# Row statistics of the last feed-forward phase taken by ScalarE sums in place of VectorE's statistics instruction

### Which function is being tuned?

```python
def _layernorm(x, axis=-1, eps=1e-05):
    m = jnp.mean(x, axis=axis, keepdims=True)
    v = jnp.var(x, axis=axis, keepdims=True)
    return (x - m) / jnp.sqrt(v + eps)

def bit_linear(x, w, b):
    gamma_x = jnp.clip(jnp.max(jnp.abs(x), axis=-1, keepdims=True), 1e-05, None)
    scale_x = 127.0 / gamma_x
    x_dq = jnp.clip(jnp.round(x * scale_x), -128.0, 127.0) / scale_x
    ...
    return jnp.einsum('bsd,hd->bsh', x_ste, w_ste) + b
...
gate = jax.nn.silu(bit_linear(x, gate_w, gate_b))      # 512 -> 2048
val = bit_linear(x, val_w, val_b)
return bit_linear(gate * val, out_w, out_b)            # 2048 -> 512
...
x = x + _L1_ffn_ref(_layernorm(x, axis=-1), ...)
```

### What was edited?

For tiles 2 to 15 of the last phase VectorE's two statistics instructions are gone. ScalarE instead passes over x twice with a running sum: once as it is (`sum_x`) and once squared, with minus the mean as bias (`square_x`). GpSimd makes minus the mean from the first sum (`centre_x`) and 1/std and the bias from the second (`rstd_of_sums`), with one more small operation than before. In tile n, `sum_x(n + 3)` stands after the quantising passes and ahead of the rounding of h; `square_x(n + 3)` stands between the rounding of h and the second half of hq. Both write a scratch tile `x_passed` that nothing reads. Tiles 0 and 1 keep VectorE's statistics. (Left out of the diff: four semaphores that the first feed-forward phase, which does not use them, no longer allocates.)

```diff
@@ -761,6 +761,8 @@
     xq = t.sb("xq", [P, D], BF16)
     xqTs = [t.sb(f"xqT{i}", [P, KC, P], BF16) for i in range(1 + crossbar)]
     nbias = t.sb("nbias", [P, 1]) if crossbar else None
+    x_sum, x_centre, x_squares, x_passed = (t.sb("x_sum", [P, 1]), t.sb("x_centre", [P, 1]), t.sb("x_squares", [P, 1]),
+                                            t.sb("x_passed", [P, D], BF16)) if skew else (None,) * 4
     stats_moments = t.sb("stats", [P, 8])
     stats, moments = stats_moments[:, 0:6], stats_moments[:, 6:8]
     var, rstd = t.sb("var", [P, 1]), t.sb("rstd", [P, 1])
...
@@ -786,6 +788,7 @@
     lny = t.sems("lny", "stats mom var rstd yn" + (" nb" if crossbar else "")) if not biased else None
     hs = t.sems("h", "max top step inv dq hq_f hq" + (" prod silu" if biased else "") + (" hq1" if crossbar else ""))
     res_ready = t.sem("res_ready") if biased else None
+    x_added, x_centred, x_squared = (t.sem("x_added"), t.sem("x_centred"), t.sem("x_squared")) if skew else (None,) * 3
     stored, storedT = t.sem("stored"), t.sem("storedT") if not biased else None
 
     x_t = src.rearrange("(t p) n -> t p n", p=P)
...
@@ -1158,6 +1161,22 @@
                 act.wait_ge(full["ynT"], row)
             act.activation(yn[:, :], y[:, :], ACT.Identity, bias=y_nbias[:, :], scale=y_rstd[:, :]).then_inc(lny["yn"], 1)
 
+        def sum_x(n):
+
+            act.wait_ge(loaded["x"], 16 * (n + 1))
+            if n > 2:
+                act.wait_ge(x_centred, n - 2)
+                act.wait_ge(x_squared, n - 2)
+            act.activation(x_passed[:, :], x_ln[:, :], ACT.Identity, accum_out=x_sum[:, :]).then_inc(x_added, 1)
+
+        def square_x(n):
+
+            act.wait_ge(x_centred, n - 1)
+            act.wait_ge(x_added, n - 1)
+            if n > 2:
+                act.wait_ge(ln["nb"], n)
+            act.activation(x_passed[:, :], x_ln[:, :], ACT.Square, bias=x_centre[:, :], accum_out=x_squares[:, :]).then_inc(x_squared, 1)
+
         def crossbar_tile(n, k, between):
             front, mid, late, _, prep = parts(k)
             if front:
...
@@ -1173,6 +1192,9 @@
                         act.activation(hid(gate, half_no), halves(area[2 * half_no]), ACT.Silu, scale=x_dq[:, 0:1]).then_inc(done["gate"], 1)
                     if half_no == 0 and between is not None:
                         between()
+                    if skew and n == 0 and half_no == 0:
+                        sum_x(2)
+                        square_x(2)
                     if skew and prep and half_no == (0 if n else 1):
                         normalise_x(n + 2)
                     if not skew and half_no == 0 and 1 <= n < NT - 1:
...
@@ -1181,6 +1203,8 @@
                 evict_xT(1)
             if skew and prep:
                 quantise_x(n + 2, 2)
+            if skew and n + 3 < NT:
+                sum_x(n + 3)
             if late:
                 normalise_y(n - 2)
             if not skew and prep:
...
@@ -1189,6 +1213,8 @@
                 act.wait_ge(hs["inv"], n + 1)
                 for half_no in range(2):
                     act.activation(hid(h, half_no), hid(h, half_no), ACT.Identity, bias=magic, scale=h_inv[:, :]).then_inc(hs["hq_f"], 1)
+                if skew and n + 3 < NT:
+                    square_x(n + 3)
                 if skew and n < NT - 1:
                     act.wait_ge(hs["hq_f"], 2 * n + 2)
                     if n > 0:
...
@@ -1270,6 +1296,21 @@
                 pool.wait_ge(chain["rstd"], n)
                 pool.tensor_scalar(nb[:, :], mom[:, 0:1], r[:, :], -1.0, ALU.mult, ALU.mult).then_inc(chain["nb"], 1)
 
+        def centre_x(n):
+            pool.wait_ge(x_added, n - 1)
+            if n > 2:
+                pool.wait_ge(ln["nb"], n)
+            pool.tensor_scalar(x_centre[:, :], x_sum[:, :], -1.0 / D, None, ALU.mult).then_inc(x_centred, 1)
+
+        def rstd_of_sums(n):
+
+            pool.wait_ge(x_squared, n - 1)
+            pool.tensor_scalar(var[:, :], x_squares[:, :], 1.0 / D, LN_EPS, ALU.mult, ALU.add).then_inc(ln["var"], 1)
+            pool.wait_ge(ln["var"], n + 1)
+            pool.tensor_tensor(rstd[:, :], var[:, :], half, ALU.pow).then_inc(ln["rstd"], 1)
+            pool.wait_ge(ln["rstd"], n + 1)
+            pool.tensor_scalar(nbias[:, :], x_centre[:, :], rstd[:, :], None, ALU.mult).then_inc(ln["nb"], 1)
+
         def round_x(n, k):
             if biased:
                 return
...
@@ -1287,7 +1328,10 @@
         def crossbar_tile(n):
 
             front, mid, _, _, prep = parts(n)
-            if n == 0:
+            if n == 0 and skew:
+                centre_x(2)
+                rstd_of_sums(2)
+            elif n == 0:
                 rstd_of(ln, moments, var, rstd, 3)
             if skew:
                 if front:
...
@@ -1302,6 +1346,8 @@
                     if n == 1:
                         pool.wait_ge(loaded["bias"], 16 * 3)
                     pool.tensor_tensor(x_res[:, :], x_res[:, :], down_b[:, :], ALU.add).then_inc(res_ready, 1)
+            if skew and n + 3 < NT:
+                centre_x(n + 3)
             if front and not (skew and n == NT - 1):
                 for half_no in range(1 if skew else 2):
                     pool.wait_ge(hs["hq_f"], 2 * n + half_no + 1)
...
@@ -1310,7 +1356,9 @@
                         pool.wait_ge(turned["hi"], 16 * n)
                     pool.tensor_tensor(hid(hq, half_no), hid(h, half_no), magic.unsqueeze(2).broadcast_to([P, 2, Q4]),
                                        ALU.subtract).then_inc(hs["hq1" if half_no else "hq"], 1)
-            if n + 3 < NT:
+            if n + 3 < NT and skew:
+                rstd_of_sums(n + 3)
+            elif n + 3 < NT:
                 rstd_of(ln, moments, var, rstd, n + 4)
             if not skew:
                 if mid:
...
@@ -1520,8 +1568,6 @@
                 y_row(n - 2)
             if front:
                 up_biased(n, 0)
-            if n == 0:
-                x_moments(2)
             if n > 0:
                 dequant_h(n - 1, n > 1)
             if not front:
...
@@ -1536,8 +1582,6 @@
             h_chain(n)
             if next_x:
                 dequant_x(n + 1)
-            if n + 3 < NT:
-                x_moments(n + 3)
             if n == NT - 1:
                 for half_no in range(2):
                     dve.wait_ge(hs["hq_f"], 2 * n + half_no + 1)
```

More of the change, by code:

```diff
@@ L777, in ffn_program @@
         y, ynT = t.sb("y", [P, D]), t.sb("ynT", [P, KC, P])
-    full = t.sems("full", "xqT gate up hqT_lo hqT y" + (" ynT" if not biased else ""))
-    done = t.sems("done", "xqT gate up hqT_lo hqT_hi y" + (" ynT" if not biased else ""))
+    full = t.sems("full", "xqT gate up y" + (" ynT" if not biased else " hqT_lo hqT"))
+    done = t.sems("done", "xqT gate up y" + (" ynT" if not biased else " hqT_lo hqT_hi"))
     turned = t.sems("turned", "x lo hi") if crossbar else None
```

### Where does the old version spend its time?

One profiled execution on the slowest core, in us unless ns is written; L12 is line 12 of the kernel. 1 busy time (PEld: TensorE's weight loads), 2 busy tenths in 40 slices (PEclk: granted clock), 3 DMA queues, 4 the chain that ended last, 5 costly groups with the idle time before them and its releaser, 6 DMA issues.

```text
span 1734.3 us, 28222 instructions
## 1 busy us (share of the span) xinstructions
PE 1643.4 (95%) x9428; PEld 1322.7 (76%) x9428; DVE 1255.7 (72%) x2762; ACT 1031.4 (59%) x2063; POOL 822.8 (47%) x902
## 2 busy tenths in 40 slices
PE   7999999888877999999999999999999999889997
PEld 7999989644446898988888888888888898744343
DVE  4333566577766787797877878778788787769996
ACT  4654546266646565675665665656666566546764
POOL 1111111265566446365463554645646446337775
PEclk9999999899998999999999999999999999989999
DMA  8755565667653211214213124121133211245553
GB/s 294 277 232 199 221 271 230 236 167 205 162 141 140 86 62 54 92 50 146 74 49 97 49 76 145 50 86 60 49 98 122 86 61 48 96 145 123 123 126 94
DMA packets 168646, 222.05 MB, mean 128 GB/s; under 512 B 82896, under 2 KB 116688, under 8 KB 164176
## 3 DMA queue, kind: packets, MB, share of 16 engines
q1 hardware_dynamic: 168528, 220.58, 39.4%
HBM read 157.23 MB, written 44.96 MB: 117 GB/s over the span
## 4 chain that ended last, share of the span: by engine, by line
PE 53%; DVE 11%; POOL 5%; issue 4%; DMA 4%; SPq 2%; ACT 1%; DVEq 0%; POOLq 0%; ACTq 0%
PE c_A L65 17%; PE c_D L65 9%; PE c_C L65 5%; PE c_B L65 5%; PE c_B L1849 3%; PE c_C L1849 3%; POOL d_h L1299 2%; PE c_C L1840 2%; PE c_D L1840 2%; DMA b_hqT<-b_hq 2%; DVE d_up L1413 2%; PE b_ps L1025 2%; PE c_A L1840 2%; PE c_B L1840 1%; DVE d_gate L1409 1%
## 5 line engine op out<-in xcount | busy, mean ns | idle before, releaser
L2016 ACT ACTIVATE c_probs<-c_probs,c_n_bias,c_q_scale 128x384 f32<-128x384 f32 (+1 forms) x256 | 192.9, 756 | 172.8 <-DVE c_n_bias L2284 171.1
L2155 POOL TENSOR_TENSOR c_k_sse<-c_k_ss,c_consts 128x2 f32<-128x2 f32 x64 | 12.6, 197 | 436.0 <-DVE c_k_ss L2239 435.9
L2295 DVE TENSOR_SCALAR c_probs<-c_probs,c_p_inv 128x384 f32<-128x384 f32 (+1 forms) x256 | 104.6, 452 | 4.5
L65 PE MATMUL c_D<-c_wq_hi,c_xnT_hi 128*128 128x512 f32 x256 | 105.7, 413 | 0.0
L65 PE MATMUL c_D<-c_wq_hi,c_xnT_lo 128*128 128x512 f32 x256 | 100.4, 392 | 0.0
L65 PE MATMUL c_D<-c_wq_lo,c_xnT_hi 128*128 128x512 f32 x256 | 99.8, 390 | 0.0
L2235 DVE TENSOR_TENSOR c_oT_lo<-c_A,c_oT_hi 128x512 fp32r<-128x512 f32 x64 | 44.2, 691 | 73.0 <-ACT c_oT_hi L2030 72.9
L65 PE MATMUL c_A<-c_probsT_hi,c_v_hi 128*128 128x512 f32 x224 | 89.2, 398 | 0.2 <-DVE c_probsT_lo L2235 0.2
L65 PE MATMUL c_A<-c_probsT_hi,c_v_lo 128*128 128x512 f32 x224 | 88.6, 395 | 0.0
L65 PE MATMUL c_A<-c_probsT_lo,c_v_hi 128*128 128x512 f32 x224 | 88.5, 395 | 0.0
L2143 POOL TENSOR_TENSOR c_q_rows<-c_q_a,c_q_b 128x512 f32<-128x512 f32 x64 | 83.5, 1305 | 6.9 <-POOL c_q_b L2139 3.8
(11 more groups left out here) (304 smaller groups left out, 5761.3 us busy)
## 6 DMA issues: line engine op xcount, KB each, us to landing
a_ffn_raw<-in_ffn_w SPq DMA_DIRECT2D x8, 3072.0 KB, 17.2
a_ffn_raw<-in_ffn_w SPq DMA_DIRECT2D x8, 2496.0 KB, 10.3
c_raw_xn<-xnT SPq DMA_DIRECT2D x64, 256.0 KB, 3.3
c_raw_ctx<-in_ctxT SPq DMA_DIRECT2D x32, 512.0 KB, 4.8
c_x_res<-xw SPq DMA_DIRECT2D x32, 512.0 KB, 3.7
xw<-c_y SPq DMA_DIRECT2D x32, 512.0 KB, 3.2
ffn_ternary<-a_ffn_out SPq DMA_DIRECT2D x4, 1536.0 KB, 15.0
ffn_ternary<-a_ffn_out SPq DMA_DIRECT2D x4, 1248.0 KB, 8.5
```

What stands on the lines that cost most here:

```text
L65: mm = pe.matmul(out, a, b, start=(k == 0), stop=(k == n - 1))
L2016: ins = act.activation(probs[:, u, j, 0:kb * P], probs[:, u, j, 0:kb * P], ACT.Exp, bias=n_bias[:, u, j:j + 1], scale=q_scale[:, u // 2, h ...
L2295: ins = dve.tensor_scalar(row, row, p_inv[:, u, j:j + 1], None, ALU.mult)
```

### What were the times without the change?

| what | value |
|---|---|
| median of 3 runs | 1733.09 us (1727.68 to 1733.93) |
| profiled execution, its time | 1736.09 us |
| its span | 1734.3 us |
| PE busy | 1643.4 us (95%) |
| DVE (VectorE) busy | 1255.7 us (72%) |
| ACT (ScalarE) busy | 1031.4 us (59%) |
| POOL (GpSimd) busy | 822.8 us (47%) |

### What was predicted before the run?

It took a loop over ScalarE, GpSimd and VectorE as the bound: two passes of 1.02 us lengthen the turn from 11.48 to 12.95 us, 1.47 us over 13 tiles, 19 us, giving 1752 us, range 1742 to 1761 us.

### Faster or slower?

New time over old: 1.0059, so slower.

The kernel with the change took 1743.7 us (median of 5 runs, 1742.39 to 1744.2) against 1733.09 us before, a ratio of 1.0059 with a 95% interval of 1.0048 to 1.007: slower by 8 to 12 us. The profiled execution took 1742.96 us, its span 1741.2 us.

What follows compares the result with a forecast made beforehand.

Steps and rivals of the forecast that it cites:

- a loop of three engines: Last phase: ScalarE's roundings and silu, GpSimd's product, VectorE's maxima and inverse step set the pace, 11.48 us a turn before.
- Relieving VectorE: VectorE, last phase: the change removes the 0.69 us statistics and the small aggregate behind them.
- The strongest case for the other side: VectorE's queue sets the pace, ScalarE absorbs its passes: 0.82 us a tile, 11 us, 1722 us; faster by over 0.5%: 0.08.
- the size of the passes: ScalarE, two added 128x512 passes on the loop: 0.80 us plus 0.22 us accumulator read, 1.02 us each.
- what was idle there: ScalarE between the quantising pass and the rounding of h, where the sum stands: only 0.57 us free.
- the forecast turn of 12.95 us: New loop through the quantising pass: 4.70 us to the product, 6.21 us to quantising's end, plus 2 x 1.02 us.
- The turn that it began from: One turn before the change, between roundings of h at 1641.30 and 1652.78: 11.48 us.
- 13 turns with both passes: Last phase: 13 tiles hold both passes, each 1.47 us longer than before, 19 us in all.
- The wait for x: ScalarE's sum may wait for x, as the statistics did once by 0.50 us, and pass that on to the rounding.

### Why was the prediction right in its direction and cause and too large in its size?

**The cause held.** The measured 1743.7 us lies near the low end of the forecast's 1742 to 1761 us. The forecast was slower, because ScalarE's two new passes stand on a loop of three engines (round h, round hq, silu, GpSimd's product, VectorE's maxima and inverse step, round h) that sets the pace, and not in the idle time that ScalarE has before it quantises x. One turn of the loop is from one rounding of h to the next, one for each tile of 128 rows. The kernel went from 1733.09 to 1743.7 us (ratio 1.0059, interval 1.0048 to 1.007), and the main cause, the place of the two passes in ScalarE's order, is shown by two runs of the old kernel with its VectorE statistics kept and two passes of the same size over a constant added. With the passes at the places of the change, the undisturbed turn (the commonest length) went from 11.19 to 11.85 us and the time up by 6.6 us. With both moved ahead of the quantising passes, the turn stayed 11.19 us and the time the same (ratio 1.0, 0.9985 to 1.0015). That those two passes were free there is true of a constant only: in the changed kernel, in the turn read, the load of the real x is issued only 4.80 us ahead of rounding h, such a load lands a median 3.0 us after it is issued, and the first of the two passes stood 4.61 us ahead.

**Relieving VectorE is worth little, as forecast.** The strongest case for the other side was that VectorE's queue set the pace, worth 11 us. With the statistics left out and nothing in their place the kernel took 1730.39 us, 3.8 us less, and the undisturbed turn was unchanged. With the passes in, the turn gains nothing from it: it was 11.85 us with VectorE's statistics and 11.84 us without them. What VectorE was spared became idle time: from 1550 to 1720 us it waited 26.4 instead of 10.0 us for GpSimd's product. The Trainium skill, in Perfetto Trace Analysis, section Optimizing Scalar/DVE Operations, says that moving work from VectorE to ScalarE may make sense where VectorE is saturated. The trace does not contradict that: VectorE was busy 126.57 of the 136.30 us of twelve turns, nearly full, yet it idled for GpSimd's product and did not set the pace, and the move did not pay.

**The step that failed is the size of the passes.** The forecast was 1.47 us a turn and 19 us in all; measured were 0.66 us a turn and 10 us in all. It reckoned 1.02 us for each pass, from a normalising pass of the same shape (0.80 us) plus reading the accumulator (0.22 us), laid end to end. Two things were wrong in that:
- The passes are shorter: 0.62 us for the sum, 0.71 us for the square. The normalising pass takes a scale and a bias per row, the square only a bias, the sum neither.
- Neighbours overlap by some 0.1 us. After the pass starts, the next real instruction starts 0.62 us later (sum) and 0.71 us later (square), accumulator read included.

So the square, which started 0.1 us before rounding h had ended, put the second half of hq 2.97 us after the start of rounding h instead of 2.41 us: 0.56 us, of which 0.54 us reached the product (5.13 instead of 4.59 us). The sum put 0.53 us between the end of quantising x and rounding h. The forecast had rightly taken off what was idle there, but it took 0.57 us of idle time from a disturbed turn; in the undisturbed one it was 0.40 us. What was left over of the sum came to 0.12 us (6.72 instead of 6.60 us from the product to rounding h), where the forecast had 0.45 us. Cutting the sum to one column in the changed kernel took 0.11 us off the turn, cutting the square 0.43 us.

0.54 + 0.12 = 0.66 us is the whole growth of the turn. Step by step, the forecast turn of 12.95 us was 4.70 + 1.02 + 6.21 + 1.02; the measured one of 11.85 us was 4.59 + 0.54 + 6.19 + 0.53. The path held, and both 1.02 were about twice too large. The turn that has a squaring pass but no sum bears it out: 11.72 against 11.22 us before.

The Trainium skill, in ScalarE: Activation LUTs, section What ACT_TABLE_LOAD costs, puts a pass at 186 ns + 0.833 ns a column, 93 ns more for each per-row scale or bias, and an overlap of about 93 ns between neighbours. For 512 columns that is an estimate of 613, 706 and 799 ns; the rows of the changed kernel say 620, 707 and 799, and the overlap read above is 0.1 us.

**The turn that it began from was not a typical one.** The forecast took 11.48 us, a turn in which VectorE's statistics waited 0.50 us for x; before, most turns are 11.18 to 11.22 us, and five of twelve are 11.31 to 11.82 us. Those longer turns went, which gives 2.0 us back. Either half of the change does that alone: with the statistics left out one turn of 11.28 us was left, and with the passes added and the statistics kept none. The forecast also counted 13 turns with both passes, where twelve have both and one the square alone: twelve at 0.66 us and one at 0.53 us (11.72 against 11.19 us) are 8.5 us.

**The wait for x was seen and not priced.** The forecast said that the sum may wait for x, and ScalarE pass the wait on. It did: the turns were 1.5 us longer for it in all, 1.25 us of that in two (12.50 and 12.45 us), and in the first tile the sum waited 3.23 us. That first tile, which has both passes ahead of a silu, was missing from the forecast altogether. Its start grew by 1.0 us net, since before the change VectorE's statistics had waited for the same load (2.83 us). With both passes reading a constant, and so no wait for x on ScalarE, the changed kernel took 1737.7 us instead of 1743.7, with 3.3 us off the start of the phase and 1.6 us off the turns. The hand-overs between ScalarE and GpSimd were all kept there, so they are not what costs.

The sum by the traces: 8.5 us for the passes, -2.0 us for the long turns that went, 1.5 us for the waits for x, 1.0 us at the start, in all 9.0 us, where the phase grew by 8.9 us and the time by 8 to 12 us. The three terms that the forecast left out come to only 0.5 us together. That they cancel is luck, and the measured time lies only 1.7 us inside the forecast's range.

### What carries over to other kernels?

Before work is moved to a less busy engine, find the place in that engine's order where it idles, and what ends that idle time. Here 1.3 us of passes a tile cost nothing ahead of a wait and 0.66 us a tile behind it. Then look whether the operand is there at that place: here the load of x was issued too late for it, and would have to move too. Price an added pass by a row with the same kind of operands, and by the distance between the starts of neighbours, not by the sum of durations. An operation that waits for a load takes that wait to the engine that it is moved to; on the engine whose order sets the pace, a late load then stops everything behind it.

### What did the runs show of the hardware that was not expected?

A VectorE scaling of 128x2 took 0.21 us in most tiles of the kernel before and 0.64 to 1.16 us in five. The timeline of the kernel before, at a turn that became 11.67 us long:

```profile
1583.88 1.27 POOL L1304 TENSOR_TENSOR d_x_res<-d_x_res,d_down_b 128x512 f32<-128x512 f32 x1 [1.51 <-DMA d_x_res<-xw]
...
1584.17 1.00 DVE L1391 TENSOR_SCALAR d_x_dq<-w_scale,d_x_step 128x2 f32<-128x2 f32 x1
...
1585.08 0.68 DVE L1359 BATCH_NORM_STATS2 d_stats<-d_x_ln 128x6 f32<-128x512 f32 x1
...
1589.18 2.37 POOL L1299 TENSOR_TENSOR d_h<-d_gate,d_up 128x1024 f32<-128x1024 f32 x1 [0.53 <-DVE d_up L1413]
```

It ended at 1585.17, with GpSimd's addition, which ended at 1585.15 and had itself started late, behind a load. VectorE's statistics started 0.79 us after rounding h (1584.29) and not together with it, as in an undisturbed turn; the product started 4.89 us after it instead of 4.59 us, and the turn was 0.48 us longer than 11.19 us. The Trainium skill, in SBUF — State Buffer, section Who interferes with whom, says that VectorE and GpSimd share a pair of ports, which some instructions of VectorE need and which one instruction holds to its end. The trace agrees in this place, and in the other four tiles too the scaling ended within 0.04 us of the end of GpSimd's addition. Four of these tiles begin the turns of 11.31, 11.63, 11.67 and 11.82 us; the fifth long turn, of 11.48 us, is the one in which the statistics waited for x. The fifth held-up scaling (0.91 us) falls in a tile that takes no statistics, and its turn was 11.18 us. With the statistics of tiles 2 to 15 left out the scaling was still held up (0.98, 1.31 and 0.99 us), but no turn but one, of 11.28 us, was over 11.20 us. So this is what I take four of the longer turns of before to be: a delay that mattered only with the statistics queued behind it. That link is read from the traces; no run kept the addition and the scaling apart.
